# Feed-forward stage of an audio tower: the rows' scales formed on GpSimd, the third tile's first gates ahead of the turning, the rows copied at the end of the third tile

## The chip, the cores and the metric

The kernel runs on one core of one Trainium2 chip. The metric is the time of one execution on the device in microseconds (us). A core has five engines with a queue of instructions each: TensorE (PE in the profile, its weight loads PEld), VectorE (DVE), ScalarE (ACT), GpSimd (POOL) and SyncE (SP). Each takes its own instructions in order, and semaphores order them against each other.

## The reference

The model is a token embedding, one attention block and one gated feed-forward block over x of shape (32, 128, 375). The change lies in the feed-forward block, which for each of the 32 blocks of 375 rows of 256 values computes:

```
def _layernorm(x, axis=-1, eps=1e-05):
    m = jnp.mean(x, axis=axis, keepdims=True)
    v = jnp.var(x, axis=axis, keepdims=True)
    return (x - m) / jnp.sqrt(v + eps)
def _act_quant(x):
    scale = 127.0 / jnp.clip(jnp.max(jnp.abs(x), axis=-1, keepdims=True), 1e-05)
    return jnp.clip(jnp.round(x * scale), -128.0, 127.0) / scale
def _bitlinear(x, w):
    return jnp.einsum('bsi,oi->bso', _act_quant(x), _weight_quant(w))
gate = jax.nn.silu(_bitlinear(x, w_gate))      # 256 -> 1024
up = _bitlinear(x, w_up)                       # 256 -> 1024
return _bitlinear(gate * up, w_down)           # 1024 -> 256
...
h = h + _L0_ffn_ref(_layernorm(h, axis=-1), w_gate, w_up, w_down)
```

## The kernel before, in words

The first three quarters of the program are the embedding and the attention stage, which the change doesn't touch. They leave the residual in on-chip memory (`resid`). Then `feed_forward_stage` works through the 32 blocks, each as three tiles of 125 rows (t = 0, 1, 2). Every engine runs the same function `iteration(it, parity)` of its own, for it from -2 to 32; the middle 28 iterations are a loop of 14 rounds with two iterations each. The order on each engine is written out by hand, and semaphores tie the engines together. An iteration holds four stages of different blocks: the gates of block `it`, the turning and scaling of the rows of block `it+1` (TURN), the normalisation of block `it+2` (NORM), and the end of block `it-1` (FINISH).

For one tile the path of the gates is this. TensorE multiplies the turned integer rows `x_ints_t` by the gate and up weights into two PSUM buffers `gate_up_ps[:, c]` (c = 0, 1 are the two halves of the 1024 columns); ScalarE applies silu with the row's scale (`gate`); VectorE multiplies by the up half (`multiply`) and finds the largest value of each row and the factor to quantise with (`largest`, the factor is `f_product_small`); GpSimd rounds to integers (`quantise_product`, `f_product_ints`); TensorE turns the integers (`turn_product`, `turned_ps`); ScalarE copies them out (`copy_turned`, `f_product_t`); TensorE multiplies by the down weights (`down`, a single buffer `down_ps`); ScalarE scales the result (`scale_down`); and GpSimd adds the residual for all three tiles at once (`add_residual`). The turning of a tile lies one slot behind its gates: `finishing` names, for slot t, the tile that is finished in it. TensorE's slot is: turn the finished tile, gates c = 0 and c = 1 of tile t, in t = 1 also `turn_x`, then `down`.

The rows of a later block go this way. GpSimd takes the mean off (`centre`), ScalarE sums the squares (`square`), VectorE finds the largest value of each row (`largest_row`), GpSimd forms the inverse root (`gain_of_x`: three small dependent instructions on 125x3 values), VectorE forms the factor and the scales in `scale_x` at the head of slot t = 0, GpSimd rounds the rows (`quantise_x`), TensorE turns them (`turn_x`) and ScalarE copies them (`copy_x`, semaphore `x_copied`), for which the first gates of the block wait. On GpSimd each wait stands alone before an increment of a spare semaphore (`wait_alone`).

`scale_x` on VectorE holds the lines that the change takes apart; all operands are 125x3 or 125x1 values in on-chip memory:

```
nc.vector.scalar_tensor_tensor(out=factor, in0=inverse, scalar=127.0, in1=limit,
                               op0=ALU.mult, op1=ALU.min).then_inc(factor_ready, 1)
for t in range(TILES):
    last = nc.vector.tensor_scalar(top[:, t:t + 1], gain[:, t:t + 1], x_amax[:, t:t + 1], MIN_AMAX, ALU.mult, ALU.max)
...
nc.vector.tensor_scalar(gate_up_scale[parity][:, 0, :], top, w.step[0:P, WG:WG + 1], None, ALU.mult)
nc.vector.tensor_scalar(gate_up_scale[parity][:, 1, :], top, w.step[0:P, WU:WU + 1], None, ALU.mult)
```

## Time and profile before

| | |
|---|---|
| median of 3 runs | 1703.21 us (1699.04 to 1704.64) |
| the profiled execution, its own time | 1702.15 us |
| span of its trace, first to last instruction | 1700.3 us |
| VectorE, ScalarE, GpSimd busy, share of the span | 88%, 78%, 64% |
| TensorE matmuls busy, share of the span | 89% |

The span is 1.85 us shorter than the execution's own time; a change of the span is taken to change the time by as much. The feed-forward stage is the last quarter of the span. A row of the time line gives start and length in us, engine, line, operation, output and inputs, and in brackets how long the engine sat idle before it and what it waited for.

### The profile page before, as it was taken

The numbers are of one execution on the slowest core, as the hardware profiler recorded it, in microseconds if no ns is written. First come the engines' busy times: TensorE is split into PE (matmuls) and PEld (weight loads), VectorE is DVE, ScalarE is ACT, GpSimd is POOL, SyncE is SP. The second block draws the span as 40 slices with busy tenths as digits, with TensorE's granted clock in tenths as the row PEclk, the third lists the DMA queues.
The fourth block names the chain that finished last, engine by engine and source line by source line (L and its number), as shares of the span: only waits on it lengthen the run. The fifth ranks groups of instructions, "written<-read, shape, count | busy, mean of one in ns | idle before, by whom it ended". The sixth has DMA issues, their size and how long they took to land. (4 is left out here: it accounts for less than half of the span.)

```text
span 1700.3 us, 38318 instructions
## 1 busy us (share of the span) xinstructions
PE 1510.3 (89%) x10468; PEld 851.8 (50%) x10468; DVE 1502.4 (88%) x3721; ACT 1334.1 (78%) x2597; POOL 1082.3 (64%) x1742
## 2 busy tenths in 40 slices
PE   3689999999999999999999999999984888888886
PEld 1244555555555555545555555455432666666664
DVE  4778999999999999999999999998844999999996
ACT  2358888888888888888888888888773888888886
POOL 2456665666666666666666666666434777777774
PEclk9999999999999999999999999999995999999999
DMA  3433333333433333343333333333201110101011
GB/s 118 141 93 111 97 91 104 104 101 101 113 88 96 106 96 101 103 112 88 102 102 93 101 106 109 88 102 104 84 3 37 28 36 28 36 27 36 27 36 37
DMA packets 115023, 139.68 MB, mean 82 GB/s; under 512 B 8581, under 2 KB 101349, under 8 KB 114466
## 3 DMA queue, kind: packets, MB, share of 16 engines
q1 hardware_dynamic: 113378, 134.43, 28.1%
q10 hardware_dynamic: 1600, 4.72, 0.8%
q8 instruction: 20, 0.33, 0.1%
q14 instruction: 25, 0.20, 0.0%
HBM read 68.81 MB, written 70.31 MB: 82 GB/s over the span
## 5 line engine op out<-in xcount | busy, mean ns | idle before, releaser
L655 DVE TENSOR_REDUCE maxima<-maxima_ps 125x1 f32<-125x375 f32 x1536 | 791.9, 542 | 53.4 <-PE maxima_ps L431 46.8
L509 ACT ACTIVATE probs<-scores_ps 125x750 f32<-125x750 f32 x768 | 594.8, 791 | 55.5 <-PE scores_ps L448 52.8
L431 PE MATMUL maxima_ps<-k_stack,q_stack 96*125 96x375 bf16 x1536 | 546.4, 360 | 40.8 <-DVE maxima L655 25.8
L431 PEld LDWEIGHTS maxima_ps<-k_stack,q_stack 96*125 96x125 bf16 x1536 | 207.2, 135 | 431.4 <-DVE maxima L655 297.1
L448 PE MATMUL scores_ps<-q_stack,k_stack 99*125 99x375 bf16 x1536 | 375.8, 326 | 5.2 <-issue 3.4
L464 PE MATMUL heads_ps<-probs,values 125*32 125x375 f32 x3072 | 322.1, 491 | 0.4 <-ACT heads_sb L516 0.3
L448 PEld LDWEIGHTS scores_ps<-q_stack,k_stack 99*125 99x125 bf16 x1536 | 207.7, 137 | 36.5 <-ACT probs L509 9.1
L1157 PE MATMUL gate_up_ps<-f_gu,f_x_ints_t 128*125 128x512 bf16 x768 | 185.9, 385 | 22.2 <-DVE f_product L1269 21.3
L965 POOL TENSOR_TENSOR attn<-attn,w_vec 125x256 f32<-125x256 f32 x96 | 69.8, 727 | 155.3 <-ACT square_junk L558 155.3
L1213 ACT ACTIVATE f_silu<-gate_up_ps,f_gate_up_scale 125x512 f32<-125x512 f32 x192 | 131.7, 686 | 37.6 <-PE gate_up_ps L1157 30.7
L1269 DVE SCALAR_TENSOR_TENSOR f_product<-gate_up_ps,f_gate_up_scale,f_silu 125x512 f32<-125x512 f32 x192 | 136.9, 745 | 4.3 <-ACT f_silu L1213 2.7
L1338 POOL TENSOR_SCALAR f_product_ints<-f_product,f_product_small 125x1024 f32<-125x1024 f32 x96 | 107.5, 1119 | 45.3 <-DVE f_product_small L1286 38.8
L1157 PEld LDWEIGHTS gate_up_ps<-f_gu,f_x_ints_t 128*125 128x125 bf16 x768 | 98.3, 138 | 75.1 <-issue 27.1
L1277 DVE TENSOR_REDUCE f_product_amax<-f_product 125x1 f32<-125x1024 f32 x96 | 116.2, 1211 | 2.3
L1220 ACT ACTIVATE f_product_t<-turned_ps 128x1000 bf16<-128x1000 int16 x96 | 96.3, 1003 | 25.3 <-PE turned_ps L1166 25.1
L535 ACT ACTIVATE qkv_tokens<-work_ps,token_scale 125x512 f32<-125x512 f32 x96 | 66.1, 688 | 52.4 <-POOL values L899 26.4
L464 PEld LDWEIGHTS heads_ps<-probs,values 125*32 125x32 f32 x3072 | 60.6, 108 | 83.2 <-issue 82.1
L1175 PE MATMUL down_ps<-f_down,f_product_t 128*125 128x256 bf16 x768 | 99.8, 273 | 2.6 <-ACT f_product_t L1220 2.6
L941 POOL TENSOR_TENSOR parts<-channels,parts 128x375 bf16<-128x375 f32 x96 | 85.7, 893 | 18.3 <-POOL parts L939 18.1
L937 POOL TENSOR_TENSOR channels<-channels,parts 128x375 f32<-128x375 f32 x96 | 85.5, 891 | 17.6 <-POOL parts L935 17.6
L1166 PE MATMUL turned_ps<-w_ident,f_product_ints 125*128 125x125 bf16 x768 | 58.8, 219 | 42.5 <-POOL f_product_ints L1338 42.5
L1175 PEld LDWEIGHTS down_ps<-f_down,f_product_t 128*125 128x125 bf16 x768 | 86.5, 137 | 13.4 <-ACT f_product_t L1220 3.4
(126 smaller groups left out, 2567.6 us busy)
## 6 DMA issues: line engine op xcount, KB each, us to landing
q_stack<-q_scratch SPq DMA_DIRECT2D x64, 562.5 KB, 4.5
q_scratch<-parts SPq DMA_DIRECT2D x64, 281.2 KB, 3.0
k_stack<-k_scratch SPq DMA_DIRECT2D x64, 281.2 KB, 5.1
q_scratch<-parts SPq DMA_DIRECT2D x64, 187.5 KB, 3.5
out<-f_result SPq DMA_DIRECT2D x32, 375.0 KB
k_scratch<-parts SPq DMA_DIRECT2D x32, 281.2 KB, 3.1
x_sb<-x SPq DMA_DIRECT2D x32, 187.5 KB, 4.6
k_scratch<-parts SPq DMA_DIRECT2D x32, 187.5 KB, 3.5
```

The lines of the kernel that those rows point to most:

```text
L431: nc.tensor.matmul(maxima_ps[0:P, u % 2, 0:T], q_stack[parity][0:ROWS, head, tile_cols(t)], k_stack[parity][0:ROWS, head // 2, :], start=T ...
L448: last = nc.tensor.matmul(scores_ps[0:P, k, g, 0:T], k_stack[parity][:, 2 * q + k, tile_cols(t)], q_stack[parity][:, 4 * q + 2 * k + g, :] ...
L464: last = nc.tensor.matmul(heads_ps[32 * i:32 * (i + 1), 0:T], values[parity][:, t, 2 * q + i // 2, :], probs[:, t, i, :], start=(t == 0), ...
L509: nc.scalar.activation(probs[:, n % TILES, 2 * k:2 * k + 2, :], scores_ps[0:P, k, :, 0:T], ACT.Exp, scale=float(D) ** -0.5).then_inc(probs ...
L655: nc.vector.tensor_reduce(maxima[:, t, head:head + 1], maxima_ps[0:P, u % 2, 0:T], axis=AX.X, op=ALU.max)\
L1157: last = nc.tensor.matmul(gate_up_ps[0:P, c, which, :], x_ints_t[parity][:, half, tile_cols(t)], gu[:, half, c0:c0 + CHUNK], start=(half = ...
L1175: last = nc.tensor.matmul(down_ps[0:P, 0:E], product_t[:, j, :], down_w[:, j, :], start=(j == 0), stop=(j == NJ - 1))
L1213: nc.scalar.activation(silu[:, c, :], gate_up_ps[0:P, c, 0, :], ACT.Silu, scale=gate_up_scale[parity][:, 0, t:t + 1]).then_inc(silu_ready, 1)
L1220: nc.scalar.activation(product_t[:, :, :], turned_ps[:, buffer, :, 0:P].bitcast(INT16), ACT.Copy).then_inc(copied, 1)
L1269: nc.vector.scalar_tensor_tensor(out=product[:, t, CHUNK * c:CHUNK * (c + 1)], in0=gate_up_ps[0:P, c, 1, :], scalar=gate_up_scale[parity][ ...
L1277: nc.vector.tensor_reduce(product_amax[:, col], product[:, t, :], axis=AX.X, op=ALU.max, apply_absolute_value=True).then_inc(product_amax_ ...
L1338: ts(product_ints[:, t, :], product[:, t, :], product_small[:, 1, t:t + 1], MAGIC, ALU.mult, ALU.add)\
```

## The change

VectorE no longer forms the scales of the gates. Its step, now `factor_of_x`, makes the factor alone, by three instructions on single values per row instead of one on 125x3 values. GpSimd multiplies gain and largest value at the head of slot t = 0 (`top_of_x`, one instruction on 125x3 values) and forms the two scales in slot t = 1, ahead of `add_residual` (`scale_x`, two such instructions, each with the lower limit and the weight's step in one). In slot t = 2 TensorE takes the first gates ahead of the turning, and ScalarE takes the first silu ahead of the copy of the turned tile. On ScalarE `copy_x` moves from slot t = 1 to the end of slot t = 2, behind the third squaring, and `scale_down` in t = 1 stands ahead of the first squaring and its wait. The waits on `scales_ready` now count two increments a block.

```
 TensorE, iteration:
+                    if t == 2 and live(it, GATE):
+                        gate_up(it, t, 0, parity)
                     if live(fb, 0):
                         turn_product(fb, ft, parity if t != 1 else 1 - parity)
+                    if t < 2 and live(it, GATE):
+                        gate_up(it, t, 0, parity)
                     if live(it, GATE):
-                        gate_up(it, t, 0, parity)
                         gate_up(it, t, 1, parity)
 ScalarE, iteration:
+                    if t == 2 and live(it, GATE):
+                        gate(it, t, 0, parity)
                     if live(fb, 0):
                         copy_turned(fb, ft, parity if t != 1 else 1 - parity)
+                    if t < 2 and live(it, GATE):
+                        gate(it, t, 0, parity)
                     if live(it, GATE):
-                        gate(it, t, 0, parity)
                         gate(it, t, 1, parity)
-                    if t == 1 and live(it, TURN):
+                    if t == 2 and live(it, NORM):
+                        square((2,), it + NORM)
+                    if t == 2 and live(it, TURN):
                         copy_x(it + TURN, 1 - parity)
+                    if live(fb, 0):
+                        scale_down(fb, ft, parity if t == TILES - 1 else 1 - parity)
                     if t == 1 and live(it, NORM):
                         act.wait_ge(centred_ready, it + NORM + 1)
                         square((0,), it + NORM)
-                    if t == 2 and live(it, NORM):
-                        square((2,), it + NORM)
-                    if live(fb, 0):
-                        scale_down(fb, ft, parity if t == TILES - 1 else 1 - parity)
 VectorE:
             def largest_row(b):
                 dve.wait_ge(centred_ready, b + 1)
+                if later(b):
+                    dve.wait_ge(top_ready, b)
+            def factor_of_x(b):
+                limit, _, inverse, factor = (x_small[:, i, :] for i in range(2, 6))
                 dve.wait_ge(x_step, b * X_STEPS + X_STEPS)
                 dve.wait_ge(amax_ready, b * 2 + 2)
+                    last = nc.vector.tensor_scalar(factor[:, t:t + 1], inverse[:, t:t + 1], 127.0, limit[:, t:t + 1], ALU.mult, ALU.min)
+                last.then_inc(factor_ready, 1)
 GpSimd:
+            def top_of_x(b):
+                wait_alone(pool, x_step, b * X_STEPS + X_STEPS, passed)
+                wait_alone(pool, amax_ready, b * 2 + 2, passed)
+                if later(b):
+                    wait_alone(pool, scales_ready, b * 2, passed)
+                tt(x_small[:, 3, :], x_small[:, 1, :], x_amax[:, :], ALU.mult).then_inc(top_ready, 1)
+            def scale_x(b, parity):
+                wait_alone(pool, top_ready, b + 1, passed)
+                if not isinstance(b, int) or b > 1:
+                    wait_alone(pool, product_ready, (b - 1) * 6, passed)
+                for i in range(2):
+                    ts(gate_up_scale[parity][:, i, :], x_small[:, 3, :], MIN_AMAX, w.step[0:P, WG + i:WG + i + 1], ALU.max, ALU.mult)\
+                        .then_inc(scales_ready, 1)
                     if t == 0 and live(it, TURN):
+                        top_of_x(it + TURN)
                         quantise_x(it + TURN)
+                    if t == 1 and live(it, TURN):
+                        scale_x(it + TURN, 1 - parity)
```

Three places show how the instructions move. On VectorE, at the head of an iteration in the loop, this stood between the last factor of one block and the first product of the next (ISA and REGISTER_ALU rows are waits and their arithmetic):

```order
L1302 SCALAR_TENSOR_TENSOR f_x_small<-f_x_small 125x3
L1305 TENSOR_SCALAR f_x_small<-f_x_small,f_x_amax 125x1 x3
L1307 REGISTER_ALU
L1309 ISA
L1310 TENSOR_SCALAR f_gate_up_scale<-f_x_small,w_step 125x3
L1311 TENSOR_SCALAR f_gate_up_scale<-f_x_small,w_step 125x3
L1264 REGISTER_ALU
L1268 ISA
L1269 SCALAR_TENSOR_TENSOR f_product<-gate_up_ps,f_gate_up_scale,f_silu 125x512
```

and this stands there in the changed kernel:

```order
L1307 ISA
L1309 TENSOR_SCALAR f_x_small<-f_x_small 125x1 x3
L1270 ISA
L1272 ISA
L1274 ISA
L1275 SCALAR_TENSOR_TENSOR f_product<-gate_up_ps,f_gate_up_scale,f_silu 125x512
```

Six small instructions, three of them on 125x3 values, have become three on single values. On GpSimd, from the rounding of the rows at the head of slot t = 0 to the adding of the residual in slot t = 1, before:

```order
L106 REGISTER_ALU
L1356 TENSOR_SCALAR f_x_ints<-f_x_centred,f_x_small 125x256 x3
L106 REGISTER_ALU x2
L1366 ISA
L1366 TENSOR_TENSOR f_x_centred<-resid,f_x_negmean 125x768
L106 ISA x2
L1338 TENSOR_SCALAR f_product_ints<-f_product,f_product_small 125x1024
L106 REGISTER_ALU
L1371 ISA
L1371 TENSOR_TENSOR f_result<-f_result,resid 125x768
```

and in the changed kernel, up to the waits of the adding (the row of the adding itself follows unchanged):

```order
L106 REGISTER_ALU
L1362 TENSOR_TENSOR f_x_small<-f_x_small,f_x_amax 125x3
L106 REGISTER_ALU
L1354 TENSOR_SCALAR f_x_ints<-f_x_centred,f_x_small 125x256 x3
L106 REGISTER_ALU x2
L1379 ISA
L1379 TENSOR_TENSOR f_x_centred<-resid,f_x_negmean 125x768
L106 ISA
L106 REGISTER_ALU
L1336 TENSOR_SCALAR f_product_ints<-f_product,f_product_small 125x1024
L1369 TENSOR_SCALAR f_gate_up_scale<-f_x_small,w_step 125x3 x2
L106 REGISTER_ALU
```

One small instruction stands ahead of the rounding and two behind the product's rounding. On ScalarE, from the end of slot t = 1 through slot t = 2, before (L1231 copies the rows, L1236 squares, L1226 scales the result, L1220 copies the turned tile, L1213 is silu):

```order
L1231 ACTIVATE f_x_ints_t0<-x_ps 128x750
L1252 REGISTER_ALU
L1236 ACTIVATE f_junk,f_x_squares<-f_x_centred 125x256
L1226 ACTIVATE f_result0<-down_ps,f_down_scale 125x256
L1236 ACTIVATE f_junk,f_x_squares<-f_x_centred 125x256
L1217 ISA
L1220 ACTIVATE f_product_t<-turned_ps 128x1000
L1208 REGISTER_ALU
L1213 ACTIVATE f_silu<-gate_up_ps,f_gate_up_scale1 125x512
L1208 REGISTER_ALU
L1213 ACTIVATE f_silu<-gate_up_ps,f_gate_up_scale1 125x512
L1236 ACTIVATE f_junk,f_x_squares<-f_x_centred 125x256
```

and in the changed kernel (the same five are L1234, L1239, L1229, L1223 and L1216):

```order
L1229 ACTIVATE f_result0<-down_ps,f_down_scale 125x256
L1262 REGISTER_ALU
L1239 ACTIVATE f_junk,f_x_squares<-f_x_centred 125x256 x2
L1211 REGISTER_ALU
L1216 ACTIVATE f_silu<-gate_up_ps,f_gate_up_scale1 125x512
L1220 ISA
L1223 ACTIVATE f_product_t<-turned_ps 128x1000
L1211 REGISTER_ALU
L1216 ACTIVATE f_silu<-gate_up_ps,f_gate_up_scale1 125x512
L1239 ACTIVATE f_junk,f_x_squares<-f_x_centred 125x256
L1233 REGISTER_ALU
L1234 ACTIVATE f_x_ints_t0<-x_ps 128x750
```

The result of the tile before comes first, the copy of the rows last, and the copy of the turned tile stands between the two silus.

## Rows read from the trace of the kernel before

**Rows 1.** The page: span and number of instructions.

```profile
span 1700.3 us, 38318 instructions
```

**Rows 2.** Windows: length, busy us of PE, PEld, DVE, ACT, POOL; clock.

```profile
1480.00:1560.00 80.00, 66.35 (x518) 48.75 (x515) 74.83 (x175) 66.26 (x127) 61.67 (x74) 1.00 0.12 34
```

**Rows 3.** Time line of VectorE, head of the first iteration of a round.

```profile
1509.58 0.97 DVE L1302 SCALAR_TENSOR_TENSOR f_x_small<-f_x_small 125x3 f32<-125x3 f32 x1 [0.46 <-POOL f_x_small L1349]
...
1511.48 1.40 DVE L1269 SCALAR_TENSOR_TENSOR f_product<-gate_up_ps,f_gate_up_scale,f_silu 125x512 f32<-125x512 f32 x2
...
1514.36 0.15 DVE L1286 TENSOR_SCALAR f_product_small<-f_product_small 125x1 f32<-125x1 f32 x1
```

**Rows 4.** Time line of GpSimd over that iteration.

```profile
1509.03 0.20 POOL L1349 TENSOR_SCALAR f_x_small<-f_x_small 125x3 f32<-125x3 f32 x1 [0.20 <-POOL f_x_small L1347]
1509.42 1.12 POOL L1338 TENSOR_SCALAR f_product_ints<-f_product,f_product_small 125x1024 f32<-125x1024 f32 x1 [0.19 <-issue]
1510.91 1.39 POOL L1356 TENSOR_SCALAR f_x_ints<-f_x_centred,f_x_small 125x256 f32<-125x256 f32 x3 [0.37 <-DVE f_x_small L1302]
1512.59 1.47 POOL L1366 TENSOR_TENSOR f_x_centred<-resid,f_x_negmean 125x768 f32 x1 [0.30 <-POOL f_x_ints L1356]
1514.89 1.12 POOL L1338 TENSOR_SCALAR f_product_ints<-f_product,f_product_small 125x1024 f32<-125x1024 f32 x1 [0.83 <-DVE f_product_small L1286]
1516.71 1.81 POOL L1371 TENSOR_TENSOR f_result<-f_result,resid 125x768 f32<-125x768 f32 x1 [0.70 <-ACT f_result L1226]
1518.88 1.12 POOL L1338 TENSOR_SCALAR f_product_ints<-f_product,f_product_small 125x1024 f32<-125x1024 f32 x1 [0.35 <-DVE f_product_small L1286]
...
1521.55 0.20 POOL L1349 TENSOR_SCALAR f_x_small<-f_x_small 125x3 f32<-125x3 f32 x1 [0.20 <-POOL f_x_small L1347]
1521.94 1.12 POOL L1338 TENSOR_SCALAR f_product_ints<-f_product,f_product_small 125x1024 f32<-125x1024 f32 x1 [0.19 <-issue]
1523.04 1.39 POOL L1356 TENSOR_SCALAR f_x_ints<-f_x_centred,f_x_small 125x256 f32<-125x256 f32 x3
```

**Rows 5.** Time line of VectorE: second tile, head of the next iteration.

```profile
1515.87 0.94 DVE L1291 TENSOR_REDUCE f_x_amax<-f_x_centred 125x3 f32<-125x768 f32 x1
...
1521.88 0.16 DVE L1302 SCALAR_TENSOR_TENSOR f_x_small<-f_x_small 125x3 f32<-125x3 f32 x1 [0.24 <-POOL f_x_small L1349]
1521.96 0.45 DVE L1305 TENSOR_SCALAR f_x_small<-f_x_small,f_x_amax 125x1 f32<-125x1 f32 x3
1522.53 0.55 DVE L1310 TENSOR_SCALAR f_gate_up_scale<-f_x_small,w_step 125x3 f32<-125x3 f32 x1
...
1523.15 1.39 DVE L1269 SCALAR_TENSOR_TENSOR f_product<-gate_up_ps,f_gate_up_scale,f_silu 125x512 f32<-125x512 f32 x2
```

**Rows 6.** Time line of TensorE's matmuls, same iteration.

```profile
1512.36 1.91 PE L1157 MATMUL gate_up_ps<-f_gu,f_x_ints_t 128*125 128x512 bf16 x8 [1.15 <-DVE f_product L1269]
...
1516.14 0.61 PE L1166 MATMUL turned_ps<-w_ident,f_product_ints 125*128 125x125 bf16 x8 [0.66 <-POOL f_product_ints L1338]
...
1520.51 1.89 PE L1157 MATMUL gate_up_ps<-f_gu,f_x_ints_t 128*125 128x512 bf16 x8
```

**Rows 7.** Time line of ScalarE, same iteration.

```profile
1514.31 0.69 ACT L1213 ACTIVATE f_silu<-gate_up_ps,f_gate_up_scale 125x512 f32<-125x512 f32 x1 [0.18 <-PE gate_up_ps L1157]
1514.89 0.79 ACT L1231 ACTIVATE f_x_ints_t<-x_ps 128x750 bf16<-128x750 int16 x1
...
1515.97 0.47 ACT L1226 ACTIVATE f_result<-down_ps,f_down_scale 125x256 f32<-125x256 f32 x1
...
1519.10 0.41 ACT L1236 ACTIVATE f_junk<-f_x_centred 125x256 bf16<-125x256 f32 x1
```

**Rows 8.** Time line: first gates, first products of blocks 0 and 30.

```profile
1301.01 3.67 PE L1157 MATMUL gate_up_ps<-f_gu,f_x_ints_t 128*125 128x512 bf16 x8 [0.89 <-ACT f_x_ints_t L1231]
...
1305.12 1.39 DVE L1269 SCALAR_TENSOR_TENSOR f_product<-gate_up_ps,f_gate_up_scale,f_silu 125x512 f32<-125x512 f32 x2
...
1667.25 1.40 DVE L1269 SCALAR_TENSOR_TENSOR f_product<-gate_up_ps,f_gate_up_scale,f_silu 125x512 f32<-125x512 f32 x2
```

More of the change, by code:

```diff
@@ L1209, in gate @@
                 if c == 0 and t == 0:
-                    act.wait_ge(scales_ready, b + 1)
+                    act.wait_ge(scales_ready, b * 2 + 2)
                 if t > 0 or later(b):
@@ L1265, in multiply @@
                 if c == 0 and t == 0:
-                    dve.wait_ge(scales_ready, b + 1)
+                    dve.wait_ge(scales_ready, b * 2 + 2)
                 if c == 0 and later(b):
@@ L1318, in iteration @@
                     if t == 0 and live(it, TURN):
-                        scale_x(it + TURN, 1 - parity)
+                        factor_of_x(it + TURN)
                     if live(it, GATE):
```

13 lines of the change are left out of this document (removed).

## The prediction, made before the changed kernel ran

> **What bounds the kernel now.** I first read the span [rows 1], then windows over the feed-forward stage. In 80 us of its steady part VectorE is busy 74.8, TensorE and ScalarE 66, GpSimd 61.7, at the full clock [rows 2]. VectorE is nearest its limit, but four engines lie within a fifth of each other, so the bound may be a loop through several of them. The waits name it, followed in the time lines from the first product of a block to that of the next. (I leave the 1500 off.)
>
> VectorE's first product starts at 11.48, and the tile's factor is ready at 14.36 + 0.15 = 14.51 [rows 3]. GpSimd rounds the tile from 14.89 to 16.01, waits 0.70 for ScalarE's result, adds the residual from 16.71, rounds the second tile from 18.88, and ends its three dependent gain instructions at 21.55 + 0.20 = 21.75 [rows 4]. Only then may VectorE start its step on the scales, at 21.88, and the next block's first product starts at 23.15 [rows 5]. From first product to end of gain it is 10.27. From there to the next product it is 1.40 here and 2.25 in the other iteration of a round (9.23 to 11.48) [rows 3, 4]. Two blocks take 2 x 10.27 + 1.40 + 2.25 = 24.19, or 12.09 a block. As a check, block 0 starts its products at 1305.12 and block 30 at 1667.25 [rows 8]: 362.13 / 30 = 12.07. This loop is the bound, and no engine alone.
>
> Its handover is long for a reason that the rows show. A 125x3 instruction that takes 0.16 when GpSimd is quiet [rows 5] took 0.97 while GpSimd rounded the third tile; it ended at 10.55, the rounding at 10.54 [rows 3, 4]. In the next iteration the 125x3 tensor_scalar at 22.53 took 0.55, to 23.08, while the rounding ran to 23.06; the three single-value instructions from 21.96 went through under the same rounding in 0.45 [rows 4, 5]. So 125x3 instructions wait out GpSimd's, and single values don't. The Trainium skill, SBUF — State Buffer, section Who interferes with whom, states that a VectorE tensor_scalar in a two-port mode, or an instruction with two inputs in SBUF, waits until a GpSimd instruction that holds the shared port pair ends. The trace agrees, with the 0.97 and the 0.55.
>
> **The change part by part.** I call the end of the gain instructions G.
>
> VectorE. From G to the first product remain a release of 0.13 (21.75 to 21.88), three single-value instructions at 0.45 and some 0.04 of issue [rows 4, 5]: 0.62 in place of 1.40 and 2.25. In the first iteration of a round the step starts 0.46 after the engine's last instruction [rows 3], of which some 0.2 is the turn of the loop and stays. VectorE alone then needs 10.40 (11.48 to 21.88) - 0.24 of idle + 0.49 = 10.65 a block [rows 3, 5].
>
> GpSimd. Three small instructions are added: one ahead of the rows' rounding, two between the first tile's rounding and the residual. None is in the trace. The nearest row, a 125x3 tensor_scalar, is 0.20 [rows 4]; I take 0.20 each. Each could pay besides the 0.19 to 0.37 that stands ahead of small or waiting instructions [rows 4]. But the rows' rounding at 23.04 followed a rounding that ran to 23.06 with no gap at all, its waits being met long before [rows 4], and what the new instructions wait for is met long before too. So I take no gap and keep both ends, 0.6 and 0.6 + 3 x 0.37 = 1.7 a block. The two scales fall where GpSimd stood idle for 0.70 [rows 4]. For that they take 0.40 instead, if ScalarE's result comes 0.30 earlier: it now follows the second silu, which ended at 15.00, and not the copy of the rows and a squaring, behind which it started at 15.97 [rows 7]. There is up to 0.97 to win and 0.30 is needed. GpSimd alone needs, from G to G: 0.19 of issue + 1.12 + 0.20 + 1.39 + 0.30 + 1.47 + 1.12 + 0.40 + 1.81 + 1.12 + 1.75 (20.00, the end of the second tile's rounding, to 21.75) = 10.87 a block [rows 4].
>
> TensorE. The third tile's gates stood behind the turning of the first tile, which waited 0.66 for GpSimd's rounding [rows 6]. Now half of them go ahead of it: the same eight matmuls in another order, at no cost of their own. It is needed: with VectorE early, the first tile's rounding becomes later than its factor. GpSimd is free for it at G + 0.19 + 1.12 + 0.20 + 1.39 + 0.30 + 1.47 = G + 4.67, while the factor is ready at G + 0.62 + 3.03 (11.48 to 14.51) and arrives 0.38 later, at G + 4.03 [rows 3, 4]. Without the new order these 0.64 would pass on to the third tile.
>
> ScalarE. The copy of the rows (0.79) moves from 14.89 to behind the third squaring, which started at 19.10 and took 0.41 and a reading of its sum [rows 7]. In the clock of before it would end near 20.3; the next block's first gates, which wait for it, started at 20.51 [rows 6]. It costs nothing while that cover of 0.2 holds; without it each 0.1 is on the loop.
>
> What is late next? The second tile, followed from G. The third tile's rounding of the block before ends at 0.19 + 1.12 = 1.31 [rows 4]. Its turning starts 0.13 later (16.01 to 16.14) and takes 0.61 [rows 4, 6]: the second tile's gates, queued behind it, start at 2.05. From gates to the second silu it is 1.95 (12.36 to 14.31) [rows 6, 7]: 4.00. Silu 0.69 [rows 7] and a hand-over of 0.06: the second product starts at 4.75. The two products took 1.36 (14.51 to 15.87), so one takes 0.68 [rows 3, 5]: the reduction of the coming rows starts at 5.43. From there to GpSimd's rounding of the second tile it is 3.01 (15.87 to 18.88) [rows 4, 5]: 8.44. From that to the end of gain it is 2.87 (18.88 to 21.75) [rows 4]: 11.31. So this loop, G to G, is longer than either engine alone. With some 0.2 for the turn of the loop in every second block I take **11.4** a block.
>
> The sum: 12.09 - 11.4 = 0.69 a block, over 29 blocks in which all stages run 20.0. At the start, the copy of block 0's rows now stands behind the centring of the next rows (1.47) [rows 4] and three squarings of some 0.4 [rows 7], less the 0.61 and 0.13 that the turning took anyway: the first gates (1301.01) move some 2 us; the first products followed 4.1 later [rows 8] with waits of their own, so I count 1.5. At the end the third tiles' early gates give back some 0.5. Net 19.0. The profiled execution took 1702.15, 1.1 less than the median of 1703.21, so 1683 by the one and 1684 by the other. I say 1684.
>
> **The rivals.**
> A, the forecast: the loop through the second tile's gates binds: 1684, with a range of its own from 1677 to 1691.
> B: GpSimd becomes the bound, as each added instruction pays its gap. Then 10.87 + 3 x 0.37 = 11.98: 0.11 x 29 - 1 = 2 saved, 1701; with half the gaps 11.43, hardly more than A; in between 1693. For it: GpSimd alone is only 0.4 below A's loop. Against: the rounding that followed without a gap.
> C: the second tile's gates don't wait as I have it, and GpSimd's 10.9 is reached: 1.2 x 29 - 1 = 34 saved, 1670; halfway 1677. For it: all four engines have less than 10.9 of their own. Against: the gates are queued behind the turning on TensorE.
> D, slower: the copy of the rows comes so late that the next block's first gates wait for it. The place is the end of the third tile on ScalarE; the cover is 0.2; from there each 0.1 goes onto the loop, and at 0.2 + 0.7 = 0.9 of lateness a block the gain is gone. At 1.2 late it is 12.4 a block: 0.3 x 29 + 1 = 10 more, 1713. For it: in order ahead of the copy now stand a result that waits for TensorE's product and two squarings. Against: ScalarE is idle 14 us in 80 [rows 2].
> E, no gain: single values wait for GpSimd like the others. Then the first product comes at G + 1.31 + 0.5 = G + 1.8, the mean of 1.40 and 2.25: 1703. The row at 21.96 speaks against [rows 5]. The Trainium skill, Perfetto Trace Analysis, section Optimizing Scalar/DVE Operations, warns that moving work between VectorE and GpSimd might not help, since they share a port; by that rule E would hold. The trace agrees for 125x3 instructions only.
>
> **How the numbers follow.** A 0.55, B 0.17, C 0.12, D 0.08, E 0.08. The time is A's. From 1672 to 1697 lie A, most of B and the nearer half of C, some 0.8; beyond lie C's end, B's end, E and D. A measurement of this kernel can tell some 0.3% (5.1 us) from no change, so faster is below 1698.1: A, C and most of B, 0.82. The same: B's end and most of E, 0.09. Slower: D and a little of E, 0.09.
>
> **What the changed profile would show.** Right: the three single-value factors take 0.45 under GpSimd's rounding; the first product follows the end of gain by 0.6 to 1.2; two blocks take about 22.8; the residual follows the two scales with next to no wait; the third tile's first half of gates no longer waits for GpSimd. Wrong: gaps of 0.2 to 0.4 around the three small GpSimd instructions (B), the second tile's silus waiting for nothing (C), TensorE's first gates waiting for the copied rows (D), single values of 0.9 (E). The forecast fails above all if TensorE is elsewhere in its queue than I have it when the third tile's rounding ends.

## The result, and the profile after

The changed kernel takes **1678.07 us** (median of 4 runs, 1677.53 to 1678.78), the kernel before 1703.91 (4 runs beside it). The ratio is 0.9855, 95% interval [0.9842, 0.9867]: some 25 us saved. The profiled execution took 1678.15. Its span, by the page:

```profile
span 1676.3 us, 38490 instructions
```

Windows, the same 80 us as [rows 2] (length, then busy us of PE, PEld, DVE, ACT, POOL, then the clock):

```profile
1480.00:1560.00 80.00, 71.61 (x559) 51.24 (x558) 74.17 (x167) 70.66 (x138) 71.88 (x101) 1.00 0.12 34
```

GpSimd rose by 10 us in 80, TensorE and ScalarE by 4 to 5, since more blocks pass in the time and GpSimd has more to do in each. VectorE fell a little though it does more blocks.

On VectorE, between the last factor of the third tile and the next block's first product, two iterations of a round (answers to [rows 3, 5]):

```profile
1507.80 0.46 DVE L1309 TENSOR_SCALAR f_x_small<-f_x_small 125x1 f32<-125x1 f32 x3 [0.32 <-POOL f_x_small L1347]
1508.45 1.41 DVE L1275 SCALAR_TENSOR_TENSOR f_product<-gate_up_ps,f_gate_up_scale,f_silu 125x512 f32<-125x512 f32 x2 [0.20 <-ACT f_silu L1216]
...
1511.53 1.41 DVE L1275 SCALAR_TENSOR_TENSOR f_product<-gate_up_ps,f_gate_up_scale,f_silu 125x512 f32<-125x512 f32 x2
1512.86 0.94 DVE L1299 TENSOR_REDUCE f_x_amax<-f_x_centred 125x3 f32<-125x768 f32 x1
...
1519.03 0.45 DVE L1309 TENSOR_SCALAR f_x_small<-f_x_small 125x1 f32<-125x1 f32 x3 [0.46 <-POOL f_x_small L1347]
1519.68 1.41 DVE L1275 SCALAR_TENSOR_TENSOR f_product<-gate_up_ps,f_gate_up_scale,f_silu 125x512 f32<-125x512 f32 x2 [0.20 <-ACT f_silu L1216]
```

The three factors take 0.46 while GpSimd's rounding runs (1507.80 to 1508.91, below): single values are not held. And the first product now waits for something new, 0.20 for ScalarE's first silu. GpSimd over the same block (answers to [rows 4]):

```profile
1507.48 0.20 POOL L1347 TENSOR_SCALAR f_x_small<-f_x_small 125x3 f32<-125x3 f32 x1 [0.20 <-POOL f_x_small L1345]
1507.80 1.11 POOL L1336 TENSOR_SCALAR f_product_ints<-f_product,f_product_small 125x1024 f32<-125x1024 f32 x1
1508.88 0.19 POOL L1362 TENSOR_TENSOR f_x_small<-f_x_small,f_x_amax 125x3 f32<-125x3 f32 x1
1509.06 1.38 POOL L1354 TENSOR_SCALAR f_x_ints<-f_x_centred,f_x_small 125x256 f32<-125x256 f32 x3
1510.74 1.47 POOL L1379 TENSOR_TENSOR f_x_centred<-resid,f_x_negmean 125x768 f32 x1 [0.30 <-POOL f_x_ints L1354]
1512.18 1.12 POOL L1336 TENSOR_SCALAR f_product_ints<-f_product,f_product_small 125x1024 f32<-125x1024 f32 x1
1513.40 0.63 POOL L1369 TENSOR_SCALAR f_gate_up_scale<-f_x_small,w_step 125x3 f32<-125x3 f32 x2
1513.99 1.82 POOL L1384 TENSOR_TENSOR f_result<-f_result,resid 125x768 f32<-125x768 f32 x1
1515.92 1.11 POOL L1336 TENSOR_SCALAR f_product_ints<-f_product,f_product_small 125x1024 f32<-125x1024 f32 x1
...
1518.60 0.20 POOL L1347 TENSOR_SCALAR f_x_small<-f_x_small 125x3 f32<-125x3 f32 x1 [0.20 <-POOL f_x_small L1345]
```

No wait for another engine is left in this block: the 0.83, 0.70 and 0.35 of [rows 4] are gone. From end of gain (G) to end of gain it is 1518.80 - 1507.68 = 11.12 us, all of it GpSimd's own instructions, its waits for itself and gaps of 0.1. In the other iteration of a round it is 11.18. TensorE and ScalarE (answers to [rows 6, 7]):

```profile
1509.02 0.60 PE L1166 MATMUL turned_ps<-w_ident,f_product_ints 125*128 125x125 bf16 x8
1509.47 1.89 PE L1157 MATMUL gate_up_ps<-f_gu,f_x_ints_t 128*125 128x512 bf16 x8
...
1512.43 1.05 PE L1157 MATMUL gate_up_ps<-f_gu,f_x_ints_t 128*125 128x512 bf16 x4
```

```profile
1510.57 1.52 ACT L1216 ACTIVATE f_silu<-gate_up_ps,f_gate_up_scale 125x512 f32<-125x512 f32 x2
```

The second tile's gates start 0.45 behind the turning and their 1.15 of waiting [rows 6] is gone; the third tile's first gates run while GpSimd still rounds the first tile. The second silus end at 1512.09, and the other half of the second product begins near 1512.2 (1511.53 + 1.41 less one half's 0.75): nobody waits there, but by a margin of 0.1 only.

The gain, block by block: block 0 has its first product at 1306.97, block 30 at 1641.88, so a block takes 334.91 / 30 = **11.16** in place of 12.07, in all 27.2 us. From the first instruction of the stage to block 0's first product it is 13.47 (1293.50 to 1306.97) in place of 12.66, and from block 30's first product to the end of the span 34.42 in place of 33.05. 27.2 - 0.8 - 1.4 = 25.0. The stage before this one ended 1.0 later in this run than in that of before, so the span shows 24.0. The rows are those of the changed kernel; the first instruction of the stage before is beside them.

```profile
1292.46 0.21 DVE L1314 TENSOR_SCALAR f_x_negmean<-resid_sum 125x96 f32<-125x96 f32 x1 [2.54 <-PEq L96]
...
1293.50 0.21 DVE L1312 TENSOR_SCALAR f_x_negmean<-resid_sum 125x96 f32<-125x96 f32 x1 [2.54 <-PEq L96]
...
1306.97 0.75 DVE L1275 SCALAR_TENSOR_TENSOR f_product<-gate_up_ps,f_gate_up_scale,f_silu 125x512 f32<-125x512 f32 x1 [1.09 <-ACT f_silu L1216]
...
1641.88 1.59 DVE L1275 SCALAR_TENSOR_TENSOR f_product<-gate_up_ps,f_gate_up_scale,f_silu 125x512 f32<-125x512 f32 x2
```

### The profile page after: what moved, and what is told of

It reads as the page before. It is cut to its first block and busy times, and to the rows that moved or that the text cites. A ratio compares the mean times of both kernels' runs of the same rounds, so it can differ in the third digit from the quotient of the medians.

```text
span 1676.3 us, 38490 instructions
## 1 busy us (share of the span) xinstructions
PE 1512.2 (90%) x10468; PEld 848.1 (51%) x10468; DVE 1471.0 (88%) x3625; ACT 1328.5 (79%) x2597; POOL 1105.2 (66%) x1838
## 5 line engine op out<-in xcount | busy, mean ns | idle before, releaser
L1157 PE MATMUL gate_up_ps<-f_gu,f_x_ints_t 128*125 128x512 bf16 x768 | 190.4, 385 | 3.6 <-ACT f_x_ints_t L1234 2.8
L1216 ACT ACTIVATE f_silu<-gate_up_ps,f_gate_up_scale 125x512 f32<-125x512 f32 x192 | 131.5, 685 | 11.0 <-PE gate_up_ps L1157 7.1
L1223 ACT ACTIVATE f_product_t<-turned_ps 128x1000 bf16<-128x1000 int16 x96 | 96.1, 1001 | 14.9 <-PE turned_ps L1166 14.9
L986 POOL TENSOR_SCALAR attn<-attn,a_small 125x256 f32<-125x256 f32 x96 | 44.5, 479 | 67.2 <-DVE a_small L727 67.2
```

The lines of the kernel that those rows point to most:

```text
L1157: last = nc.tensor.matmul(gate_up_ps[0:P, c, which, :], x_ints_t[parity][:, half, tile_cols(t)], gu[:, half, c0:c0 + CHUNK], start=(half = ...
L1216: nc.scalar.activation(silu[:, c, :], gate_up_ps[0:P, c, 0, :], ACT.Silu, scale=gate_up_scale[parity][:, 0, t:t + 1]).then_inc(silu_ready, 1)
L1223: nc.scalar.activation(product_t[:, :, :], turned_ps[:, buffer, :, 0:P].bitcast(INT16), ACT.Copy).then_inc(copied, 1)
```

## The experiments

All runs are set against the kernel before on the same chip. The last column is the length of the feed-forward stage in the one profiled run (from the instruction on `f_x_negmean` above to the end of the span); it leaves out what the attention stage varies by from run to run. The medians of the kernel before lie up to 1.7 us apart on the different chips, so where two changed kernels are compared, the stage is given beside the medians.

| run | median us | ratio to before, 95% interval | stage us |
|---|---|---|---|
| kernel before | 1703.91 | | 407.84 |
| changed kernel | 1678.07 | 0.9855 [0.9842, 0.9867] | 382.80 |
| scales_only | 1685.53 | 0.9900 [0.9884, 0.9917] | 391.02 |
| orders_only | 1701.25 | 0.9994 [0.9985, 1.0004] | 406.04 |
| factor3 | 1681.21 | 0.9873 [0.9856, 0.9889] | 386.79 |
| gates_behind | 1687.69 | 0.9916 [0.9899, 0.9932] | 391.86 |
| copy_early | 1675.74 | 0.9855 [0.9835, 0.9875] | 381.75 |
| scales_twice | 1693.32 | 0.9949 [0.9934, 0.9965] | 397.71 |
| centred_two | 1677.23 | 0.9864 [0.9844, 0.9884] | 381.05 |
| gain_short | 1677.67 | 0.9860 [0.9837, 0.9882] | 382.41 |
| row_later | 1694.99 | 0.9954 [0.9942, 0.9966] | 400.17 |
| row_later_centred_two | 1692.67 | 0.9937 [0.9924, 0.9949] | 398.42 |
| all_three | 1694.55 | 0.9950 [0.9937, 0.9962] | 398.54 |
| row_last_centred_two | 1691.96 | 0.9924 [0.9908, 0.9940] | 395.05 |

### The two halves of the change: scales_only, orders_only

`scales_only` has the scales on GpSimd and the factors by single values, and all of TensorE's and ScalarE's order as before (ScalarE's silu `gate` moves like `gate_up`, and `square` and `scale_down` go back to where they stood; here and below `...` stands for lines left out):

```
 TensorE, iteration:
-                    if t == 2 and live(it, GATE):
-                        gate_up(it, t, 0, parity)
                     if live(fb, 0):
                         turn_product(fb, ft, parity if t != 1 else 1 - parity)
-                    if t < 2 and live(it, GATE):
+                    if live(it, GATE):
                         gate_up(it, t, 0, parity)
...
 ScalarE, iteration:
...
-                    if t == 2 and live(it, TURN):
+                    if t == 1 and live(it, TURN):
                         copy_x(it + TURN, 1 - parity)
...
```

> The changed kernel with the order of gates, turning, copy and scaling on TensorE and ScalarE as before; only the scales on GpSimd and the single-value factors remain. Theory L (the gain is the handover on VectorE, freed of waiting out GpSimd's rounding): nearly all of the gain stays, 1680 to 1688, and the first product follows the end of gain by 0.6 to 1.0. Theory O (the gain is the new order, the small instructions matter little): 1695 to 1704.

It was 1685.53: two thirds of the gain come from the scales and the single-value factors, without the new orders, and the first product follows G by 0.77 and 0.98 (block by block in turn), as theory L had it. `orders_only` is the other half: the new orders, with `scale_x` on VectorE as before.

> The kernel before with only the new orders on TensorE and ScalarE; the scales stay on VectorE in 125x3 instructions. Theory L: the handover stays at 1.4 and 2.25 from the end of gain, and what is won is the residual's wait of 0.70 alone, at most 0.5 a block: 1689 to 1700. Theory O: 1678 to 1685.

It was 1701.25, no change that can be measured, and a little less gain than either theory had. Its time line, VectorE and GpSimd:

```profile
1508.37 0.97 DVE L1308 SCALAR_TENSOR_TENSOR f_x_small<-f_x_small 125x3 f32<-125x3 f32 x1 [0.46 <-POOL f_x_small L1355]
...
1515.06 1.82 POOL L1377 TENSOR_TENSOR f_result<-f_result,resid 125x768 f32<-125x768 f32 x1 [0.25 <-ACT f_result L1229]
...
1517.68 1.12 POOL L1344 TENSOR_SCALAR f_product_ints<-f_product,f_product_small 125x1024 f32<-125x1024 f32 x1 [0.80 <-DVE f_product_small L1292]
```

The 125x3 factor is still held (0.97). The adding of the residual waits 0.25 in place of 0.70, but the rounding behind it then waits 0.80 for VectorE in place of 0.35 [rows 4]: the wait has only moved. So the first half alone gains, the second alone doesn't, and together they gain 8 us more than the first: here the order on TensorE is worth something only once VectorE runs ahead of it.

### The held instruction: factor3

The factor by one instruction on 125x3 values again, all else as in the changed kernel:

```
-                for t in range(TILES):
-                    last = nc.vector.tensor_scalar(factor[:, t:t + 1], inverse[:, t:t + 1], 127.0, limit[:, t:t + 1], ALU.mult, ALU.min)
-                last.then_inc(factor_ready, 1)
+                nc.vector.scalar_tensor_tensor(out=factor, in0=inverse, scalar=127.0, in1=limit,
+                                               op0=ALU.mult, op1=ALU.min).then_inc(factor_ready, 1)
```

> The changed kernel with the factor formed by one 125x3 scalar_tensor_tensor as before instead of three single-value instructions. Theory L: that instruction waits until GpSimd's rounding of the third tile ends, 1.2 to 1.3 after the end of gain, the first product comes some 0.5 later than in the changed kernel, and VectorE has no slack for it: 1690 to 1698. Theory M (it is the number of instructions on VectorE that mattered, one in place of three is better still): 1675 to 1678.

It was 1681.21: only some 3 us more (4.0 by the stage) of the 12 to 20 that I expected. By the intervals of the ratios these 3 us are not clear of noise; the rows show where they come from. In the time lines of VectorE and GpSimd, both iterations of a round:

```profile
1509.15 1.12 POOL L1335 TENSOR_SCALAR f_product_ints<-f_product,f_product_small 125x1024 f32<-125x1024 f32 x1
1509.16 0.17 DVE L1308 SCALAR_TENSOR_TENSOR f_x_small<-f_x_small 125x3 f32<-125x3 f32 x1 [0.33 <-POOL f_x_small L1346]
...
1509.82 1.41 DVE L1275 SCALAR_TENSOR_TENSOR f_product<-gate_up_ps,f_gate_up_scale,f_silu 125x512 f32<-125x512 f32 x2 [0.48 <-ACT f_silu L1216]
...
1520.29 1.12 POOL L1335 TENSOR_SCALAR f_product_ints<-f_product,f_product_small 125x1024 f32<-125x1024 f32 x1
1520.39 1.02 DVE L1308 SCALAR_TENSOR_TENSOR f_x_small<-f_x_small 125x3 f32<-125x3 f32 x1 [0.46 <-POOL f_x_small L1346]
```

In the first the instruction began in the same 0.01 us as GpSimd's rounding and took 0.17; in the second it began 0.1 later and took 1.02, to 1521.41, the very end of the rounding (1520.29 + 1.12). So the instruction is held when it comes behind GpSimd's, but not at once. Over the feed-forward stages of the kernel before, `orders_only` and `factor3`, all 39 such instructions that began 0.09 to 0.19 after a rounding took 0.93 to 1.03, and all 51 that began between 0.18 before it and 0.06 after it took 0.16 to 0.19. In the first iteration the product waited 0.48 for silu anyway. Being held costs every second block some 0.3, which is 0.14 a block by the stage (3.99 / 29).

### The order of the third tile's gates and of the rows' copy: gates_behind, copy_early

`gates_behind` puts the third tile's first gates behind the turning again (and, likewise, its first silu behind the copy); `copy_early` moves `copy_x`, the third squaring and `scale_down` back:

```
 gates_behind, TensorE:
-                    if t == 2 and live(it, GATE):
-                        gate_up(it, t, 0, parity)
                     if live(fb, 0):
                         turn_product(fb, ft, parity if t != 1 else 1 - parity)
-                    if t < 2 and live(it, GATE):
+                    if live(it, GATE):
                         gate_up(it, t, 0, parity)
...
 copy_early, ScalarE:
...
-                    if t == 2 and live(it, TURN):
+                    if t == 1 and live(it, TURN):
                         copy_x(it + TURN, 1 - parity)
...
```

> The changed kernel with the third tile's gates and silu behind the turning and its copy as before, on both engines. If the third tile's silu is late without the new order, by the changed kernel's rows by about 0.2 a block (turning from 13.43, gates 13.9, silu after the copy at 15.0 to 15.7 against a product at 15.52): 1681 to 1688. If VectorE's slack of 0.4 at the end of gain absorbs it: 1677 to 1679.

> The changed kernel with the copy of the rows back in the second tile's slot and the result of the tile before behind it and the first squaring, as before. In the changed kernel ScalarE stands idle 0.52 ahead of that result, so the copy would fit there in part; GpSimd's adding of the residual starts at 13.99 behind its two scales, and the result would be ready at about 13.6. So no change of more than 0.1 a block: 1675 to 1681. If the earlier result is what lets the residual follow the scales: 1684 to 1692.

`gates_behind` was 1687.69, 9.6 more than the changed kernel, 9.1 by the stage (0.31 a block); GpSimd waits again for VectorE's third factor:

```profile
1512.93 1.12 POOL L1330 TENSOR_SCALAR f_product_ints<-f_product,f_product_small 125x1024 f32<-125x1024 f32 x1 [0.39 <-DVE f_product_small L1286]
```

`copy_early` was 1675.74 at the same ratio as the changed kernel. So of the orders the early gates are all that shows, and the moved copy is worth nothing that can be measured.

### Is GpSimd the bound? scales_twice, centred_two, gain_short

`scales_twice` forms the two scales a second time, into a buffer that nobody reads:

```
                     wait_alone(pool, product_ready, (b - 1) * 6, passed)
+                if later(b):
+                    wait_alone(pool, spare_done, b * 2, passed)
+                for i in range(2):
+                    ts(spare[:, i, :], x_small[:, 3, :], MIN_AMAX, w.step[0:P, WG + i:WG + i + 1], ALU.max, ALU.mult)\
+                        .then_inc(spare_done, 1)
...
```

> The changed kernel with GpSimd's two scale instructions done twice, the first time into a spare tile that nobody reads: 0.63 more on GpSimd in the second tile's slot, off the loop through the second tile's gates. Theory G (in the changed kernel GpSimd alone is the bound: its rows stand end to end over 11.1 a block): all of it shows, 0.6 to 0.7 x 29 = 17 to 20, 1695 to 1698. Theory A (the loop through the second tile's gates is the bound, GpSimd has slack): less than half, 1678 to 1687.

It was 1693.32, 15.3 more (14.9 by the stage), or some 0.5 a block (over 29), between the two theories and nearer to G. The pairs took 0.63 and 0.60, and lengthen GpSimd's row by 0.60:

```profile
1507.38 0.63 POOL L1373 TENSOR_SCALAR f_spare<-f_x_small,w_step 125x3 f32<-125x3 f32 x2
1507.98 0.60 POOL L1376 TENSOR_SCALAR f_gate_up_scale<-f_x_small,w_step 125x3 f32<-125x3 f32 x2
```

So GpSimd has some 0.1 a block to spare and no more. Then two ways to relieve it: `centred_two` keeps the centred rows in two buffers, so that the centring needn't wait 0.30 for the rows' rounding; `gain_short` has ScalarE multiply the inverse by 127 and VectorE's factor form the limit from the gain itself, so that GpSimd's third gain instruction falls away.

```
 centred_two:
-        x_centred = sb("f_x_centred", [P, TILES, E], FP32)
+        x_centred = [sb(f"f_x_centred{p}", [P, TILES, E], FP32) for p in range(2)]
...
 gain_short, ScalarE (in t = 2), VectorE and GpSimd:
+                nc.scalar.activation(x_small[:, 2, :], x_small[:, 4, :], ACT.Copy, scale=127.0).then_inc(inverse_scaled, 1)
...
-                    last = nc.vector.tensor_scalar(factor[:, t:t + 1], inverse[:, t:t + 1], 127.0, limit[:, t:t + 1], ALU.mult, ALU.min)
+                    last = nc.vector.tensor_scalar(factor[:, t:t + 1], gain[:, t:t + 1], MAX_FACTOR, inverse[:, t:t + 1], ALU.mult, ALU.min)
...
-                wait_alone(pool, x_step, b * X_STEPS + 2, passed)
-                ts(x_small[:, 2, :], x_small[:, 1, :], MAX_FACTOR, 0.0, ALU.mult, ALU.add).then_inc(x_step, 1)
```

> The changed kernel with two buffers for the centred rows, so that GpSimd's centring no longer waits 0.30 for the end of the rows' rounding. Theory G alone: 0.2 to 0.3 x 29 = 6 to 9 less, 1669 to 1672. Theory A: none, 1677 to 1679. Both loops as near each other as the changed kernel's rows say (11.12 and 11.08): 1676 to 1678.

> The changed kernel without GpSimd's third gain instruction: ScalarE multiplies the inverse by 127 after the rows' copy, and VectorE's single-value factor takes the gain itself times the limit. That takes 0.40 (0.20 and the 0.20 ahead of it) from GpSimd and from the loop through the second tile's gates alike, and adds some 0.2 to ScalarE. Theories G and A: 0.4 x 29 = 11.6 less, 1665 to 1669, where VectorE's own 10.65 a block comes near. If VectorE or ScalarE binds first: 1672 to 1678.

Neither gained anything that can be measured (1677.23 and 1677.67, the stage 381.05 and 382.41). So GpSimd is not alone at the bound. In `centred_two` the wait of 0.30 is gone, and GpSimd waits for VectorE's factor of the second tile instead, by 0.25 to 0.37 in nearly every block, while VectorE waits for the end of gain in every block:

```profile
1511.73 1.12 POOL L1336 TENSOR_SCALAR f_product_ints<-f_product,f_product_small 125x1024 f32<-125x1024 f32 x1 [0.31 <-DVE f_product_small L1292]
...
1514.88 0.46 DVE L1309 TENSOR_SCALAR f_x_small<-f_x_small 125x1 f32<-125x1 f32 x3 [0.46 <-POOL f_x_small L1347]
```

That is the loop of the kernel before: from G to the first product 0.71 and 0.87, and from there to the next G 10.32 and 10.37, so 11.13 in the mean of two blocks. The time lines of `gain_short`, GpSimd, ScalarE and VectorE, show another chain:

```profile
1504.38 0.15 DVE L1301 TENSOR_SCALAR f_product_small<-f_product_small 125x1 f32<-125x1 f32 x1
...
1504.90 1.12 POOL L1347 TENSOR_SCALAR f_product_ints<-f_product,f_product_small 125x1024 f32<-125x1024 f32 x1 [0.22 <-issue]
...
1506.73 1.00 ACT L1224 ACTIVATE f_product_t<-turned_ps 128x1000 bf16<-128x1000 int16 x1 [0.34 <-PE turned_ps L1167]
...
1507.75 1.40 ACT L1217 ACTIVATE f_silu<-gate_up_ps,f_gate_up_scale 125x512 f32<-125x512 f32 x2
1507.91 1.12 POOL L1347 TENSOR_SCALAR f_product_ints<-f_product,f_product_small 125x1024 f32<-125x1024 f32 x1 [0.52 <-DVE f_product_small L1301]
...
1508.57 1.41 DVE L1284 SCALAR_TENSOR_TENSOR f_product<-gate_up_ps,f_gate_up_scale,f_silu 125x512 f32<-125x512 f32 x2 [0.51 <-ACT f_silu L1217]
...
1515.47 0.15 DVE L1301 TENSOR_SCALAR f_product_small<-f_product_small 125x1 f32<-125x1 f32 x1
...
1519.21 0.46 DVE L1320 TENSOR_SCALAR f_x_small<-f_x_small 125x1 f32<-125x1 f32 x3 [0.52 <-issue]
1519.81 1.41 DVE L1284 SCALAR_TENSOR_TENSOR f_product<-gate_up_ps,f_gate_up_scale,f_silu 125x512 f32<-125x512 f32 x2
```

GpSimd now waits 0.52 for VectorE's third factor, and VectorE 0.51 for the first silu. Followed from the second tile's factor (1504.38 + 0.15): GpSimd rounds that tile at 1504.90, TensorE turns it, ScalarE copies it at 1506.73 behind a wait for TensorE, and only then, at 1507.75, comes the next block's first silu; the first product follows at 1508.57, VectorE goes through its first and second tile with the reduction of the coming rows, and ends the next second tile's factor at 1515.62. That is 11.09 us round. My prediction had not seen this loop. It holds one iteration of a round only: in the other VectorE stands 0.52 ahead of its factors, for nothing that the profile shows, and the product follows them without a wait (1519.81); from the product at 1508.57 that is 11.24, all VectorE's own order and this gap. So three chains lie at 11.1 to 11.2 a block: GpSimd's own sequence, the loop of before by `centred_two`, and by `gain_short` VectorE's order with the first silu.

### The reduction elsewhere: row_later, row_later_centred_two, all_three, row_last_centred_two

The reduction of the coming rows (0.94, and a reciprocal) lies in that loop, so I moved it: to the third tile ahead of its largest value (`row_later`), the same with `centred_two`, with `centred_two` and `gain_short` (`all_three`), and behind the third tile's last factor (`row_last_centred_two`).

```
 row_later:
-                    if t == 1 and live(it, NORM):
+                    if t == 2 and live(it, NORM):
                         largest_row(it + NORM)
 row_last_centred_two (and the two buffers of centred_two):
-                    if t == 1 and live(it, NORM):
-                        largest_row(it + NORM)
                     if live(it, GATE):
                         largest(it, t)
+                    if t == 2 and live(it, NORM):
+                        largest_row(it + NORM, parity)
```

> The changed kernel with VectorE's reduction of the coming rows (1.07 us) done in the third tile, between its product and its largest value, instead of in the second tile. This takes the reduction out of the way from the first product to the second tile's factor. It takes nothing from GpSimd and nothing from VectorE's sum. Theory T (three chains tie at 11.1 us a block: GpSimd's own instructions, the loop through the second tile's gates, the loop through ScalarE's copy and the first silu): both loops fall below GpSimd, GpSimd alone stays at 11.0 to 11.1, so 1674 to 1678 us, almost nothing gained. Theory L (the loops bind and GpSimd has slack of 0.3 us a block or more): 0.3 x 29 = 9, so 1666 to 1670.

> The kernel with the reduction in the third tile, and the centred rows in two buffers, so that GpSimd's centring no longer waits for the squares and its 0.30 us ahead is gone. Each of the two alone is worth little. Theory T (three chains tie): the loops are below GpSimd by the first edit and GpSimd is at 10.75 to 10.85 by the second, so 0.25 to 0.35 x 29 = 7 to 10 us less than the changed kernel: 1667 to 1671. Rival V (VectorE's order, with its reduction now in the third tile, delays the third tile's factor and gives it all back): 1675 to 1679.

> The reduction in the third tile, the centred rows in two buffers, and ScalarE instead of GpSimd scaling the inverse (GpSimd's gain is two instructions instead of three, some 0.4 us shorter). Theory T: GpSimd comes to some 10.4 us a block and VectorE's own 10.65 to 10.7 is then the longest; 0.4 x 29 = 12 us less than the changed kernel: 1665 to 1668. Rival V (VectorE's order gives it back, since VectorE never runs without waits here): 1672 to 1678.

> The centred rows in two buffers, and VectorE's reduction of the coming rows (0.94 and a reciprocal of 0.1 more) neither in the second tile nor ahead of the third tile's largest value, but behind the third tile's last small value, just ahead of the factor. In the run with the reduction in the third tile, a loop was closed through the third tile's second gates: from VectorE's last value of the third tile (1504.53) over GpSimd's rounding, the rows' rounding, the centring, the first tile's rounding, the turning, the second half of the third tile's gates, their silu, the product and the reduction to the same value a block later (1516.26), 11.73 us, and 10.66 without the reduction's 1.07. Theory T (chains that tie at 11.1 in the changed kernel: GpSimd's own with its wait for the squares, the loop through the second tile's gates, the loop through the first silu; and this one when it gets the reduction): with the reduction out of all three loops and GpSimd at 10.8, the block takes 10.8 to 11.0, 0.15 to 0.35 x 29 = 5 to 10 less than the changed kernel: 1668 to 1673 us. Rival V (VectorE's sequence itself is the bound in any order: its 10.65 plus the wait of some 0.5 for the third tile's second silu, since the factor now comes after the reduction): 1675 to 1682.

All four missed on the wrong side: 1694.99, 1692.67, 1694.55 and 1691.96, 14 to 17 us more than the changed kernel, 12 to 17 by the stage (0.4 to 0.6 a block); relieving GpSimd gave back little or none of it. In `row_later` VectorE, GpSimd and ScalarE:

```profile
1517.14 0.15 DVE L1292 TENSOR_SCALAR f_product_small<-f_product_small 125x1 f32<-125x1 f32 x1
...
1517.60 1.12 POOL L1336 TENSOR_SCALAR f_product_ints<-f_product,f_product_small 125x1024 f32<-125x1024 f32 x1 [0.72 <-DVE f_product_small L1292]
...
1522.37 0.47 ACT L1229 ACTIVATE f_result<-down_ps,f_down_scale 125x256 f32<-125x256 f32 x1 [0.52 <-PE down_ps L1175]
...
1525.72 0.75 DVE L1275 SCALAR_TENSOR_TENSOR f_product<-gate_up_ps,f_gate_up_scale,f_silu 125x512 f32<-125x512 f32 x1 [0.68 <-ACT f_silu L1216]
...
1528.87 0.15 DVE L1292 TENSOR_SCALAR f_product_small<-f_product_small 125x1 f32<-125x1 f32 x1
```

The third tile's second product now waits 0.68 for its silu in every block; with the reduction still ahead of it in the second tile this wait was covered. Then the reduction comes on top, and GpSimd waits 0.72 for the third factor. The loop, from that factor (1517.14 + 0.15) to the same one a block later (1528.87 + 0.15), takes 11.73: GpSimd's rounding at 1517.60, TensorE's turning, second gates and down product, ScalarE's result (which waits for it), two squarings, silu, copy and second silu, the second half of the product at 1525.72, the reduction, the largest value, the factor. In the expectation of the last run I had led this loop over the centring and the turning of the first tile; ScalarE runs without a gap from the result on, so it goes over TensorE's down product. Behind the third factor the reduction is out of that loop but in another, as the rows of `row_last_centred_two` on VectorE, TensorE and ScalarE show:

```profile
1506.54 1.41 DVE L1275 SCALAR_TENSOR_TENSOR f_product<-gate_up_ps,f_gate_up_scale,f_silu 125x512 f32<-125x512 f32 x2
...
1507.44 1.91 PE L1157 MATMUL gate_up_ps<-f_gu,f_x_ints_t 128*125 128x512 bf16 x8 [0.72 <-DVE f_product L1275]
...
1510.60 0.47 ACT L1229 ACTIVATE f_result<-down_ps,f_down_scale 125x256 f32<-125x256 f32 x1 [0.52 <-PE down_ps L1175]
...
1513.95 0.75 DVE L1275 SCALAR_TENSOR_TENSOR f_product<-gate_up_ps,f_gate_up_scale,f_silu 125x512 f32<-125x512 f32 x1 [0.51 <-ACT f_silu L1216]
...
1517.94 1.40 DVE L1275 SCALAR_TENSOR_TENSOR f_product<-gate_up_ps,f_gate_up_scale,f_silu 125x512 f32<-125x512 f32 x2
```

From the first product (1506.54) the second gates, which waited 0.72 for it, then the down product, for which the result waits 0.52, ScalarE's row up to the second silu, for which VectorE waits 0.51, and from there the reduction and the factor to the next first product at 1517.94: 11.40, and 11.6 in the mean of two blocks (1499.27 to 1522.46, from the second tile's largest value to that of two blocks later, is 23.19). In each of the three places tried the reduction lies in a loop, and the second tile is the cheapest of them. Theory T, that the chains could be shortened together, was not borne out: I found no version that beats the changed kernel by what can be measured.

## Why the prediction was right, and where it was off

I forecast 1684 with a range from 1672 to 1697 and measured 1678. The direction and most of the size held: the handover on VectorE was the lever. But the loop that I named as the next bound is not the one. It came out 0.25 shorter than forecast, and that other chains lie only 0.1 above it, inside my range, was luck.

- **The handover**, forecast 0.62 from G to the first product: 0.77 and 0.88 (1507.68 to 1508.45, 1518.80 to 1519.68), of which 0.20 is the new wait for silu. The direction was right, and `scales_only` shows that this part carries most of the gain. The size was short: in `centred_two`, with that wait nearly gone, the handover is still 0.71 and 0.87, and with it the loop of before takes 11.13 where 0.62 + 10.27 = 10.89 follows from my terms. I had taken this loop to be out of the way.
- **Single values aren't held** (rival E excluded): 0.46 under a running rounding. The Trainium skill, Perfetto Trace Analysis, section Optimizing Scalar/DVE Operations, warns that work moved between VectorE and GpSimd might not help; here `scales_only`, which moves the scales and leaves VectorE single values only, gained some 17 us. `factor3` puts the holding of the factor at 3 us; how the rest divides between the scales' own time and the holding of them no run separates. An estimate from rows of before: the factor was held by 0.81 in one iteration of a round (0.97 less 0.16), the first scale by some 0.3 in the other (0.55 less the 0.25 of the scale behind it, below), together 0.55 a block of the 1.0 by which the handover got shorter.

```profile
1522.99 0.25 DVE L1311 TENSOR_SCALAR f_gate_up_scale<-f_x_small,w_step 125x3 f32<-125x3 f32 x1
```

- **No gap per added GpSimd instruction** (rival B): the first stands directly behind the rounding. But the price of the two scales was mis-sized: they took 0.63, with 0.1 ahead of them, where I had 0.40. GpSimd alone needs 11.12, not 10.87. In so far B was right in part: GpSimd did become a bound, with gaps of 0.1 and not 0.37.
- **The loop through the second tile's gates** (A), forecast 11.31 and 11.4 with the turn of the loop. The step that failed is its first: the gates start 0.45 after the turning starts, not 0.61, and the turning itself 0.10 earlier, so 1.79 after G in place of 2.05. The trace of before had the 0.45 already, behind the turning of 1516.14 [rows 6]:

```profile
1516.59 1.89 PE L1157 MATMUL gate_up_ps<-f_gu,f_x_ints_t 128*125 128x512 bf16 x8
```

From there on it goes as I had it (the reduction at G + 5.18, forecast 5.43). The 0.2 for the turn of the loop was too much as well: 11.12 and 11.18 in the two iterations of a round. Nobody waits for the second tile's silus, by 0.1, so this loop is just below the 11.12 of the block and not its bound. That is half of rival C; C's 1670 wasn't reached because GpSimd's sum is larger, because the loop of before is, and because of the loop over ScalarE's copy and the first silu, which I had not walked.
- **The third tile's early gates are needed**: right (`gates_behind`, 9.1 us of the stage). I had put 0.64 a block on them; it is 0.31.
- **The copied rows come late** (rival D, slower): no wait for them in the steady part, and moving them back changes nothing that can be measured (`copy_early`). I had counted on the result's earlier place on ScalarE to save the residual's wait; with that order undone `copy_early` is as fast, so it was not needed.
- **Start and end**: 0.8 lost at the start (forecast 1.5), and 1.4 lost at the end, where I had 0.5 gained.

So the blocks saved 27.2 where I had 20.0, the ends lost 2.2 where I had 1.0, and 25.0 stands against my 19.0: the 6 us between 1684 and 1678. What stays open: whether the three chains at 11.1 to 11.2 can be shortened at once without lengthening another.

## What to carry to other kernels

When no engine is busy all the time (here VectorE was nearest, at 74.8 of 80 us), the bound may be a loop through several of them: walk each loop that closes through an engine's own order, not only the one that waits now, since here several lay within 0.1 us of each other. The old loop belongs among them, at its new length. A step taken out of such a loop pays only down to the next one, and an instruction moved out of one loop can land in another that its old place had covered. Edits worth 17 us and nothing alone were worth 25 together, so a part should be tried both alone and left out.

## What the runs showed of the hardware

- A VectorE instruction with two 125x3 inputs took 0.16 to 0.19 when it began up to 0.06 after a GpSimd rounding, and 0.93 to 1.03, to the rounding's end, when it began 0.09 to 0.19 after it (90 cases in three kernels). The Trainium skill, SBUF — State Buffer, section Who interferes with whom, has the lock, which whoever issues first keeps for the whole instruction. The trace agrees with that for the later starts; that it fell on every second block only was new to me.
- Three VectorE instructions on single values took 0.45 to 0.46 under the same rounding.
- Two GpSimd instructions on 125x3 values with a weight's single value as one operand took 0.63 together, where the 125x3 instruction with constants took 0.20.
